# Graph attention layer on Trainium2: masking products moved between the third and fourth step of transpositions

### Which function is being tuned?

```python
q = (q_nodes @ Wq + bq).reshape(n, heads, d_head)
k = (k_edges @ Wk + bk).reshape(e, heads, d_head)
v = (v_edges @ Wv + bv).reshape(e, heads, d_head)
score = jnp.einsum('ehd,ehd->eh', q[dst], k) * scale
seg_max = jax.ops.segment_max(score, dst, num_segments=n)
ex = jnp.exp(score - seg_max[dst])
denom = jax.ops.segment_sum(ex, dst, num_segments=n)
attn = ex / denom[dst]
weighted = (v * attn[..., None]).reshape(e, dim)
agg = jax.ops.segment_sum(weighted, dst, num_segments=n)
return agg @ Wo + bo
```

### What was edited?

For units 1 to 195 the masking products leave `score(n)` and are issued inside `keys(n)`, behind its first three transpositions. Unit 0 and the units of the second part keep the old order. The masking products keep their two waits, no instruction is added or taken away, and the other engines' programs are the same.

```diff
     def tensor(pe):
+        def masks(n):
+
+            out = of_scores(n)
+            pe.wait_ge(m["l1_hot"], n + 1)
+            need(pe, m["exp_ready"], n - 1)
+            for j in range(unit(n)[2] * SGC):
+                pe.matmul(out[:, j * P:(j + 1) * P], m["others"][:, ring(n, OTHERS), j, :], m["out_b"][:, :], start=(j % 4 == 0), stop=False, skip_group_check=True)
+
         def score(n):
             out, wide = of_scores(n), unit(n)[2]
-            pe.wait_ge(m["l1_hot"], n + 1)
-            need(pe, m["exp_ready"], n - 1)
-            for j in range(wide * SGC):
-                pe.matmul(out[:, j * P:(j + 1) * P], m["others"][:, ring(n, OTHERS), j, :], m["out_b"][:, :], start=(j % 4 == 0), stop=False, skip_group_check=True)
+            if n == 0 or unit(n)[0] != "first":
+                masks(n)
             pe.wait_ge(m["copied"], number["keys", n] + wide)
...
                 last.then_inc(m["turned"], 1)
+                if h == 0 and n > 0 and unit(n)[0] == "first":
+                    masks(n)
```

### What did one profiled run look like?

The page is one execution under the profiler, slowest core; times in us unless marked ns, Lnnn a source line. Parts: engine busy times, 40 slices in busy tenths (PEclk is TensorE's granted clock), DMA queues, the critical chain, the costliest instruction groups (busy, mean ns, idle before and its releaser), DMA issues.

```text
span 3282.4 us, 63589 instructions
## 1 busy us (share of the span) xinstructions
PE 2659.5 (81%) x20446; PEld 1943.1 (59%) x20446; DVE 2409.7 (73%) x4642; ACT 1868.0 (57%) x6125; POOL 2122.8 (65%) x2014
## 2 busy tenths in 40 slices
PE   3446765988888887885670499999999999999988
PEld 2114442555555554553340388888888887888878
DVE  7799998999998888986960255555555556888876
ACT  0234447888887777873550255555555555666653
POOL 2388887888888888888877688888888881000000
PEclk9556666999999999997675799999999999999999
DMA  3255453555555555556896899999999997777751
GB/s 93 88 184 180 166 182 115 167 176 167 176 170 179 170 183 169 179 172 203 271 299 218 283 363 360 362 369 361 360 358 359 360 363 239 222 222 223 222 173 39
DMA packets 407231, 750.45 MB, mean 229 GB/s; under 512 B 47610, under 2 KB 283214, under 8 KB 406906
## 3 DMA queue, kind: packets, MB, share of 16 engines
q1 hardware_dynamic: 277866, 438.42, 42.0%
q0 software_dynamic: 96160, 291.60, 23.9%
q10 hardware_dynamic: 32880, 16.39, 1.7%
HBM read 500.16 MB, written 246.06 MB: 227 GB/s over the span
## 4 chain that ended last, share of the span: by engine, by line
PE 56%; POOL 19%; DVE 8%; issue 8%; ACT 4%; DMA 1%; DVEq 0%; POOLq 0%; SPq 0%; ACTq 0%
POOL table_s L575 18%; PE bank L1579 12%; PE bank L1606 12%; PE bank L1588 7%; PE bank L1597 6%; PE bank L1005 6%; PE bank L900 4%; PE bank L1573 3%; PE bank L986 3%; DVE parts L809 3%; ACT work L690 2%; PE bank L947 1%; POOL ring L563 1%; PE bank L1956 1%; DVE row_base L749 1%
## 5 line engine op out<-in xcount | busy, mean ns | idle before, releaser
L575 POOL DMA_INDIRECT table_s<-ring,place x1612 | 1854.8, 1151 | 481.5 <-issue 442.5
L651 ACT ACTIVATE row_base<-row_base 128x196 f32<-128x196 f32 x1414 | 495.8, 355 | 215.1 <-DVE row_base L745 215.1
L1682 DVE TENSOR_REDUCE gmax<-bank 128x1 f32<-128x384 f32 (+1 forms) x400 | 301.4, 753 | 279.8 <-PE bank L1579 270.4
L1641 ACT COPY exT<-bank 128x384 f32<-128x384 f32 x596 | 268.0, 483 | 404.6 <-PE bank L1597 400.7
L1579 PE MATMUL bank<-kT,G 128*128 128x512 f32 (+2 forms) x1192 | 472.9, 505 | 0.3 <-ACT kT L1634 0.3
L1606 PE MATMUL bank<-kv_rows,exT 128*128 128x129 f32 x3576 | 465.8, 275 | 0.1
L1634 ACT COPY kT<-bank 128x384 f32<-128x384 f32 x596 | 274.9, 485 | 288.0 <-PE bank L1588 286.3
L1606 PEld LDWEIGHTS bank<-kv_rows,exT 128*128 128x128 f32 x3576 | 431.5, 192 | 0.5 <-issue 0.5
L690 ACT CAST work<-bank 128x392 bf16<-128x392 f32 x784 | 353.5, 501 | 136.7 <-PE bank L986 125.0
L1005 PE MATMUL bank<-parts,work 128*128 128x384 bf16 x2401 | 429.6, 330 | 0.0
L1588 PE MATMUL bank<-ident,kv_rows 128*128 128x128 f32 x1788 | 298.2, 279 | 137.7 <-DMA kv_rows<-table_s 137.2
(11 more groups left out here) (301 smaller groups left out, 3944.8 us busy)
## 6 DMA issues: line engine op xcount, KB each, us to landing
kv_rows<-table_s SPq DMA_DIRECT2D x196, 816.0 KB
ring<-in_kv SPq DMA_DIRECT2D x278, 512.0 KB
kv_rows<-table_s SPq DMA_DIRECT2D x204, 408.0 KB, 4.0
ring<-in_kv POOLq DMA_DIRECT2D x124, 512.0 KB
table_s<-ring,place POOLq DMA_INDIRECT x1612
G<-G_dram SPq DMA_DIRECT2D x400, 64.0 KB
G_dram<-gst ACTq DMA_DIRECT2D x50, 256.0 KB, 4.4
x_dram<-xres ACTq DMA_DIRECT2D x5, 640.0 KB, 5.2
```

The lines of the kernel that those rows point to most:

```text
L575: pool.indirect_dma_start(out=m["table_s"], out_offset=bass.IndirectOffsetOnAxis(ap=m["place"][0:n, i, k:k + 1], axis=0), in_=m["ring"][0: ...
L651: last = nc.scalar.activation(at, at, ACT.Identity, accum_out=m["place_f"][:, i % 2, h * STREAMS // 2 + k:h * STREAMS // 2 + k + 1])
L1682: dve.tensor_reduce(gmax, of_scores(n), AX_X, ALU.max).then_inc(m["reduced"], 1)
```

### What were the times without the change?

| | |
|---|---|
| median of 3 runs | 3288.93 us (3287.18 to 3289.50) |
| the profiled execution: its own time | 3284.15 us |
| its span | 3282.4 us |
| TensorE busy | 2659.5 us (81%) |
| VectorE busy | 2409.7 us (73%) |
| GpSimd busy | 2122.8 us (65%) |
| ScalarE busy | 1868.0 us (57%) |
| mean granted clock of TensorE | 0.895 |
| DMA, mean over the span | 229 GB/s |

### Did it help?

Change in run time: -1.3%.

The median went from 3288.97 us (4 runs) to **3245.70 us** (4 runs, 3243.24 to 3251.21), a ratio of 0.9872 with a 95% interval of 0.9857 to 0.9887. The profiled execution took 3247.23 us, with a span of 3245.5. Forecast were 3251.7 us and a range of 3244 to 3272. In a later set on one chip the changed kernel had 3249.06 us against 3286.68 (ratio 0.9884, 0.9869 to 0.9899). So the forecast median lies 6.0 us above the first set's and 2.6 above the later one's.

A forecast was written before the change was run, and what follows sets the result against it. The prediction took PE's rounds in the last layer's first part as the bound, with POOL close behind. -38 us for the rounds and +0.8 at the border gave -37.2, from 3288.93 to 3251.7 us, range 3244 to 3272.

The forecast's parts named there:

- Steps 1 and 3: Masks before the fourth transposition step end PE's wait for ACT's weights copy, -0.20 us a round; later keys' copy delays nothing.
- Step 2: PE's loss behind the masks leaves the scores and returns ahead of the fourth transposition step: +0.06 - 0.06 = 0.
- Step 5: POOL's step stays held to three PE rounds, now 12.98 us instead of 13.56, so POOL ends 33 us sooner.
- the catch: POOL running into DVE's one-hot product is held until its end, so its step settles on three rounds.
- Step 6: Before the extra units, PE waits for SP's load, which needs POOL's last scatter: a new stall of +0.8 us.
- Step 7: The stage's DMA rate rises from 361 to 377 GB/s without limiting the round; taken at nothing.
- POOL as the bound: POOL's loop limits PE's gain: partial loss, 3260 to 3282 us, chance 0.12; all of it, 3285 us, chance 0.04.
- the slower rival: POOL is caught by DVE more often, ten rounds in three steps, 14.4 us a step: 3345 us, chance 0.04.

The follow-up runs named there:

- a later run: The changed kernel with the late loads of rows issued from SP's queue instead of POOL's; 3238.54 us, ratio 0.9848 to the kernel before.
- eight-part run: The changed kernel with POOL's small copy of a late step cut in eight parts that write the same values; 3256.69 us.

### Why was the prediction right?

The direction, the mechanism and the range were right. Point by point:

- Steps 1 and 3, the wait goes and no other takes its place: shown. The round without the masks in the gap is 4.521 again, with them at another place in the gap 4.284. No wait of the scores for the keys' copy appeared.
- Step 2, "I take 0.06, since the scores are the nearest row": **the term that was mis-sized**. It measured 0.006. The scores share the f32 form, but their weights load takes 190 ns and that of a transposition 140, and those loads stood in the trace; that this is the reason is argued, as said above. I had named 0 as the low end, worth 11 us; the 0.054 that I put too high make 10 us over 194 rounds. The round came out 0.041 below the forecast, which is 8 us, since the wait with its refill was 0.19 and the loss at the scores 0.056, each a little under what I had put.
- Step 5, POOL is held to three rounds: shown, at three lengths of the round (13.56 at 4.52, 13.06 at 4.355, 12.85 at 4.284) and with 0.76 us of added work. Wrong in it was the 12.31 for POOL's own work, called a step without a hit, which is 12.0. It made the catch look narrower than it is.
- Step 6, the new stall at the border: 0.8 us were forecast, and 4.6 measured. The mechanism was right, the size not, for two reasons. The shorter round brought PE to the border 8 us sooner than I had reckoned and POOL only 5 to 6 (38.5 us against 33, counted from the layer's start), since POOL gains 62 x 3 rounds at most for PE's 194. The load was used 3.3 us after its issue, not 4.0, which took 0.7 back. And a stall costs more than its idle time: 2.6 us idle and then about 1.4 us more for the same sum at half the clock.
- Step 7, the DMAs: right at 380 GB/s, and at 387 in a later run. By the figure of the Trainium skill in "DMA: Bandwidth & Descriptors", section "Where 436 GB/s comes from" (about 358 GB/s), the stage could not have gone faster. The measurement decides against it here, with one core at work. That section forms its figure as the share of one core when two divide 716 GB/s.
- Rivals: POOL as the bound came true in part, at the border only. The eight-part run shows the slower rival's rule at work for nine steps (14.1 to 14.4 us), 13 us in all and not 56.

The two errors had opposite signs, 8 us too little gained in the rounds and 4 us too little lost at the border. That is why the sum, 37.2 us against the layer's 40.6, was closer than its terms, and it is luck. The median fell by 43.3 us in the first set and by 37.6 in the later one, so the medians of two sets differ by about as much as the forecast missed the first.

### What carries over to other kernels?

An engine at 100% busy can still wait in every round. Compare two groups of the same form in one round, and put independent work between the step that fills a buffer and the step that needs it empty. To price a change of neighbours behind a short bf16 matmul, look for a place where the next weights load has the same length; here the price went with that length and not with the form alone. When the leading engine gets faster, find the engine that follows it with a period tied to the leader's, and reckon the border where they meet, with what the clock lost behind an idle time of some us in the trace.

### What did the runs show of the hardware that was not expected?

- GpSimd's loop locks to VectorE's: a DMA issue that meets VectorE's one-hot product ends 0.84 us behind it, so nearly all of 62 steps ran at three rounds, 12.85 us, and 0.76 us of extra GpSimd work a step vanished in 50 of them.
- Behind 2.5 to 2.6 us of idle time TensorE ran near half its clock, 0.52 to 0.55 granted over 3.5 us; 12 matmuls took 2.75 to 2.95 us instead of 1.50.
- A 128x128 bf16 matmul ahead of an f32 one costs 54 to 56 ns where the f32 weights load is 190 ns long, and 6 ns where it is 140.
- One core moved 387 GB/s for 700 us with the DMA share at 1.03, and at 361 GB/s the share had already read 1.00: the share at its top doesn't say that the DMAs are the limit.
